# Maxima of an attention unit in six steps of one bank, three banks each for maxima and scores, and new step orders for three engines

**Profile.** How to read it: one execution, slowest core, us unless ns; L and a number is a source line. 1 busy time by engine, 2 the same in 40 slices (tenths; PEclk the granted TensorE clock), 3 DMA queues, 4 the chain that set the end, 5 groups by cost and what they waited for, 6 DMA issues and landing times.

```text
span 134.3 us, 2906 instructions; the slowest of 8 cores (133.1 to 134.3 us)
## 1 busy us (share of the span) xinstructions
PE 127.1 (95%) x1038; PEld 108.7 (81%) x1038; DVE 91.6 (68%) x241; ACT 85.8 (64%) x180; POOL 39.0 (29%) x69
## 2 busy tenths in 40 slices
PE   5996999999999999999999999999999999999972
PEld 4755998989899999999999768877777778777731
DVE  0486989899465668788556677869689688581122
ACT  4116685864641768742588894777687868679930
POOL 3242334559067888300005881000030000000000
PEclk9999999999999999999999996899999999999997
DMA  4999997000000009974860165538720000000002
GB/s 78 181 302 299 267 318 274 0 0 0 2 5 0 0 27 306 278 198 132 211 170 11 34 176 132 132 78 198 153 62 5 0 0 5 0 0 5 0 13 65
DMA packets 6811, 13.82 MB, mean 103 GB/s; under 512 B 1172, under 2 KB 2814, under 8 KB 6670
## 3 DMA queue, kind: packets, MB, share of 16 engines
q1 hardware_dynamic: 6634, 13.62, 37.6%
q10 hardware_dynamic: 164, 0.02, 0.1%
HBM read 7.22 MB, written 1.74 MB: 67 GB/s over the span
## 4 chain that ended last, share of the span: by engine, by line
PE 61%; DVE 14%; DMA 9%; POOL 6%; ACT 3%; issue 3%; SPq 1%; DVEq 0%; ACTq 0%
PE banks L1149 59%; DMA x_tok<-x_dram 4%; DMA W1s<-k_held 2%; DVE actT L996 2%; DMA k_held<-ka 2%; POOL ln L705 1%; POOL ka L835 1%; DVE stats L878 1%; DVE gt L925 1%; DVE zs L935 1%; PE banks L1385 1%; POOL zl L732 1%; POOL qa L835 1%; POOL k L824 1%; POOL ka L834 1%
## 5 line engine op out<-in xcount | busy, mean ns | idle before, releaser
L533 ACT ACTIVATE experts<-banks 128x512 f32<-128x512 f32 x48 | 27.2, 601 | 7.7 <-PE banks L1149 6.9
L1084 DVE TENSOR_REDUCE mx<-banks 128x2 f32<-128x768 f32 x28 | 25.8, 952 | 7.6 <-PE banks L1149 7.5
L611 ACT ACTIVATE sil<-banks,pack 128x384 f32<-128x384 f32 (+1 forms) x32 | 16.7, 526 | 18.3 <-PE banks L1149 18.1
L1149 PE MATMUL banks<-xh,W1s 128*128 128x384 f32 (+1 forms) x128 | 25.6, 321 | 0.3 <-DVE actT L996 0.2
L996 DVE SCALAR_TENSOR_TENSOR actT<-banks,pack,sil 128x384 f32<-128x384 f32 (+1 forms) x32 | 17.3, 549 | 6.8 <-ACT sil L611 6.3
L1149 PE MATMUL banks<-experts,actT 128*128 128x128 f32 x160 | 20.6, 276 | 0.0
L1149 PEld LDWEIGHTS banks<-xh,W1s 128*128 128x128 f32 x128 | 19.5, 190 | 1.2 <-ACT xh L483 0.5
L1149 PEld LDWEIGHTS banks<-experts,actT 128*128 128x128 f32 x160 | 19.5, 191 | 0.2 <-issue 0.2
L1149 PE MATMUL banks<-xl,W1s 128*128 128x384 f32 (+1 forms) x64 | 14.7, 311 | 0.2 <-DVE xl L890 0.2
L981 DVE SCALAR_TENSOR_TENSOR x_tok<-banks,w,x_tok 128x128 f32<-128x128 f32 x40 | 11.8, 345 | 3.7 <-PE banks L1149 2.9
L709 POOL TENSOR_TENSOR W1s<-experts,W1s 128x512 fp32r<-128x512 f32 x7 | 9.1, 1303 | 13.9 <-ACT W1s L475 12.2
(11 more groups left out here) (223 smaller groups left out, 204.4 us busy)
## 6 DMA issues: line engine op xcount, KB each, us to landing
experts<-experts_dram SPq DMA_DIRECT2D x7, 384.0 KB, 12.3
qp<-qp SPq DMA_DIRECT2D x1, 1792.0 KB, 8.5
W1s<-kz SPq DMA_DIRECT2D x2, 624.0 KB
pack<-pack_dram SPq DMA_DIRECT2D x1, 1028.0 KB, 14.9
W1s<-kz SPq DMA_DIRECT2D x2, 432.0 KB
pack<-pack_dram SPq DMA_DIRECT2D x1, 578.5 KB, 9.0
W1s<-k_held SPq DMA_DIRECT2D x4, 144.0 KB
W1s<-kz SPq DMA_DIRECT2D x2, 192.0 KB
```

Of the source, the lines that this page charges most:

```text
L533: S.activation(pT[:, n % 8, :], bank[score_bank(n)[0]], ACT.Exp).then_inc(p_ready, 1)
L611: S.activation(sil[:, u % 2, 0:n], bank[2 * (u % 2)][:, 0:n], ACT.Silu, bias=b1[:, j, e:e + 1]).then_inc(sil_ready, 1)
L1084: V.tensor_reduce(best, scores.rearrange("p (k r n) -> p r k n", k=3, r=2), AX.XY, ALU.max).then_inc(a_used, 1)
L1149: return pe.matmul(o, l, r_, start=first, stop=last, **k)
```

**Starting point.**

| | us |
|---|---|
| median of 3 runs | 136.61 (136.29 to 136.81) |
| profiled execution, its own time | 136.24 |
| span of the slowest core in it (first to last instruction) | 134.3 |
| span of the other cores | 133.1 to 133.9 |
| busy in the span: PE, PEld, ACT, DVE, POOL | 127.1, 108.7, 85.8, 91.6, 39.0 |

**Task.**

```python
# T = 1024 tokens, BLOCK = 64, GBL = 4, H = 16 heads, d = 8
k_str = k[:, :, :Lg].reshape(B, Hn, ns, GBL, d)[:, :, :, -1, :]
...
w = jnp.einsum('bhnqd,bhnkd->bhnqk', fq, fk) * scale + fmask   # strided keys, then the block's own
w = jax.nn.softmax(w, axis=-1)
o1 = jnp.einsum('bhnqk,bhnkd->bhnqd', w, fv).reshape(B, Hn, L, d)
...
return attn_out @ c_proj_w + c_proj_b
...
x = x + _L1_attn_ref(xn, ...) + _L1_ffn_ref(xn, ...)
```

**Patch.** From the second unit on, the maxima of a unit are computed in six steps instead of four, each of one bank with 512 columns: for each of the two tiles, one step for two heads' strided keys, one for the other two heads' strided keys, and one for the local keys of all four heads (two matmuls of 256 columns). VectorE reduces one bank a step, and in N takes the larger of the two partial maxima of each head before it goes on. The maxima use the three banks 0, 1, 2 in turn, the scores the three banks 4, 5, 3, and the last eight score steps five banks. The three step lists are written anew. The first unit's maxima keep their four steps.

```diff
--- before.py
+++ after.py
@@ -86,6 +86,8 @@
 UNITS = HG * PAIRS
 PW = 2 * P
 SETS = 2 * len(PARTS)
+END_SETS = 8
+MAXIMA = 6
 
 MID = CHUNKS[0][1] * P
 FIRST = (("Q", 0, MID), ("K", 0, MID), ("K", MID, TOK), ("Q", MID, OWN))
@@ -98,8 +100,10 @@
 
 LEAD_MB = (6, 7, 4, 5, 6, 7, 4, 2, 5, 7, 7)
 AB = ((0, 1), (2, 3))
-SB = (4, 5)
-END_SB = (1, 3, 4, 5)
+MAX_B = (0, 1, 2)
+FREED = (4, 5)
+SB = (4, 5, 3)
+END_SB = (1, 2, 5, 3, 4)
 UB1, FB1 = (4, 5), (1, 3)
 OB = 7
 
@@ -116,20 +120,22 @@
 
 
 PE_STEPS = steps_of("""
-    A00 A01 A02 A03 V01 A10 M00 A11 S00 A12 S01 A13 S02 S03 A20 S04 A21 S05 M10 P00 P01 P02 A22 S10 A23 S11 W00
-    A30 S12 S13 A31 M20 S14 Y01 P10 S15 A32 S20 A33 S21 S22 P11 P12 S23 A40 S24 A41 M30 W10 S25 A42 S30 S31 A43
-    S32 P20 P21 P22 S33 A50 S34 M40 A51 S35 W20 A52 S40 S41 A53 S42 A60 P30 P31 P32 S43 A61 M50 S44 A62 W30 S45
-    A63 S50 S51 A70 S52 P40 P41 P42 S53 A71 M60 W40 S54 S55 A72 A73 S60 S61 P50 P51 S62 S63 M70 P52 S64 S65 S70
-    W50 S71 S72 P60 P61 P62 S73 S74 S75 T60 P70 P71 U00 P72 F00 T70 X10 F10 F11
+    A00 A01 A02 A03 V01 A10 M00 A11 A12 A13 S00 S01 S02 A14 S03 A15 S04 A20 S05 A21 A22 P00 P01 P02 A23 M10 A24
+    A25 W00 S10 S11 S12 A30 A31 A32 M20 S13 S14 A33 S15 A34 Y01 S20 S21 S22 A35 S23 A40 A41 P10 P11 P12 A42 M30
+    S24 A43 A44 S25 S30 A45 W10 S31 S32 A50 A51 A52 P20 P21 P22 S33 A53 A54 M40 S34 A55 S35 A60 W20 S40 S41 S42
+    A61 S43 A62 A63 M50 P30 P31 P32 A64 S44 A65 S45 S50 A70 W30 S51 S52 S53 A71 A72 M60 P40 P41 P42 A73 A74 S54
+    A75 S55 S60 W40 S61 S62 P50 P51 P52 M70 S63 S64 S65 W50 S70 S71 P60 P61 P62 S72 S73 T60 S74 S75 P70 P71 U00
+    P72 F00 T70 X10 F10 F11
 """)
 ACT_STEPS = steps_of("""
-    M00 V01 S00 S01 S02 S03 S04 S05 M10 O00 S10 S11 S12 S13 M20 S14 S15 S20 S21 S22 O10 S23 S24 M30 S25 S30 S31
-    S32 O20 S33 S34 M40 S35 S40 S41 S42 O30 S43 M50 S44 S45 S50 S51 S52 O40 S53 M60 S54 S55 S60 S61 S62 M70 O50
-    S63 S64 S65 S70 S71 S72 O60 S73 S74 S75 U00 O70 X10
+    M00 V01 S00 S01 S02 S03 S04 S05 O00 M10 S10 S11 S12 M20 S13 S14 S15 S20 S21 S22 S23 O10 M30 S24 S25 S30 S31
+    S32 O20 S33 M40 S34 S35 S40 S41 S42 M50 S43 O30 S44 S45 S50 S51 S52 S53 M60 O40 S54 S55 S60 S61 S62 O50 M70
+    S63 S64 S65 S70 S71 O60 S72 S73 S74 S75 U00 O70 X10
 """)
 DVE_STEPS = steps_of("""
-    A00 A01 A02 A03 N00 A10 A11 A12 A13 N10 A20 A21 A22 A23 N20 W00 A30 A31 A32 Y01 A33 N30 A40 A41 W10 A42 A43
-    N40 A50 A51 A52 W20 A53 A60 N50 A61 A62 W30 A63 A70 N60 A71 W40 A72 A73 N70 W50 T60 F00 T70 X10 F10 F11
+    A00 A01 A02 A03 N00 A10 A11 A12 A13 A14 A15 A20 N10 A21 A22 A23 A24 A25 N20 A30 A31 A32 A33 A34 W00 A35 Y01
+    A40 N30 A41 A42 A43 A44 A45 W10 A50 A51 N40 A52 A53 A54 A55 N50 A60 W20 A61 A62 A63 A64 A65 N60 A70 W30 A71
+    A72 A73 A74 W40 A75 N70 W50 T60 F00 T70 X10 F10 F11
 """)
 ALL_STEPS = EARLY_STEPS + GAP_STEPS + RAMP_STEPS + PE_STEPS
 
@@ -149,10 +155,30 @@
 
 def score_bank(n):
 
-    k = n - UNITS * SETS + 2 * len(END_SB)
-    if k < 0:
-        return SB[n % len(SB)], n - len(SB)
-    return END_SB[k % len(END_SB)], n - len(END_SB) if k >= len(END_SB) - len(SB) else None
+    k = n - UNITS * SETS + END_SETS
+    return SB[n % len(SB)] if k < 0 else END_SB[k % len(END_SB)]
+
+
+def score_bank_last(n):
+
+    return max((k for k in range(n) if score_bank(k) == score_bank(n)), default=None)
+
+
+def maxima_step(g, i):
+
+    return i if g == 0 else STRIPS + MAXIMA * (g - 1) + i
+
+
+def maxima_bank(n):
+
+    return MAX_B[(n - STRIPS) % len(MAX_B)]
+
+
+def maxima_before(n):
+
+    if n < STRIPS:
+        return n - 1
+    return max(n - len(MAX_B) + 1, STRIPS - 1 + (maxima_bank(n) in AB[(STRIPS - 1) % 2]))
 
 
 FILLS = fill_banks()
@@ -264,7 +290,8 @@
         kz0 = sb("kz", [P, GH, KC], F32R)
         kz12 = W1s[:, 0:2 * KE, :].rearrange("p e n -> p (e n)").rearrange("p (k r c) -> p k r c", k=2, r=GH)
         kz = [kz0[:, :, :], kz12[:, 0, :, :], kz12[:, 1, :, :]]
-        mx = sb("mx", [P, 2, 2, GH])
+        mx = sb("mx", [P, 2, 2, 2, GH])
+        best4 = sb("best4", [P, 2, GH])
         nm = sb("nm", [P, 2, 2, GH, 2], F32R)
         rd = sb("rd", [P, 2, 2 * GH])
 
@@ -320,6 +347,7 @@
         k0_ready, split_ready, g_high = sem("k0_ready"), sem("split_ready"), sem("g_high")
         q_out, q_rows, k_out = [sem(f"q_out{c}") for c in range(2)], [sem(f"q_rows{k}") for k in range(1, 4)], [sem(f"k_out{k}") for k in range(2)]
         a_ps, a_used, n_hi, n_ready = sem("a_ps"), sem("a_used"), sem("n_hi"), sem("n_ready")
+        n_top = sem("n_top")
         v_ready, s_ps, p_ready, p_used = sem("v_ready"), sem("s_ps"), sem("p_ready"), sem("p_used")
         on_ready, rd_ready, on_done = sem("on_ready"), sem("rd_ready"), sem("on_done")
         oT_ready, f_ps, out_ready, out_done = sem("oT_ready"), sem("f_ps"), sem("out_ready"), sem("out_done")
@@ -530,7 +558,7 @@
                     act.wait_ge(s_ps, n + 1)
                     if n >= 8:
                         act.wait_ge(p_used, (n - 8) // 2 + 1)
-                    S.activation(pT[:, n % 8, :], bank[score_bank(n)[0]], ACT.Exp).then_inc(p_ready, 1)
+                    S.activation(pT[:, n % 8, :], bank[score_bank(n)], ACT.Exp).then_inc(p_ready, 1)
                 elif kind == "O":
                     act.wait_ge(p_used, len(PARTS) * (g + 1))
                     if g >= 2:
@@ -1074,19 +1102,26 @@
                                     bank[wk.misc()][:, 0:(hi - lo) * D].rearrange("p (t d) -> p t d", d=D),
                                     ALU.add).then_inc(m_used[wk.misc()], 1)
                 elif kind == "A":
-                    tile, n = 2 * (g % PAIRS) + i // 2, 4 * g + i
+                    n = maxima_step(g, i)
                     dve.wait_ge(a_ps, n + 1)
-                    lo, best = AB[n % 2][0], mx[:, g % 2, i // 2, 2 * (i % 2):2 * (i % 2) + 2]
                     if n < STRIPS:
-                        V.tensor_reduce(best, banks[:, lo:lo + 2, 0:KW], AX.X, ALU.max).then_inc(a_used, 1)
+                        lo = AB[n % 2][0]
+                        V.tensor_reduce(mx[:, g % 2, 0, i // 2, 2 * (i % 2):2 * (i % 2) + 2], banks[:, lo:lo + 2, 0:KW],
+                                        AX.X, ALU.max).then_inc(a_used, 1)
+                    elif i % 3 < 2:
+                        V.tensor_reduce(mx[:, g % 2, 0, i // 3, 2 * (i % 3):2 * (i % 3) + 2],
+                                        bank[maxima_bank(n)].rearrange("p (k r n) -> p r k n", k=2, r=2),
+                                        AX.XY, ALU.max).then_inc(a_used, 1)
                     else:
-                        scores = banks[:, lo:lo + 2, :].rearrange("p b n -> p (b n)")[:, 0:3 * PW]
-                        V.tensor_reduce(best, scores.rearrange("p (k r n) -> p r k n", k=3, r=2),
-                                        AX.XY, ALU.max).then_inc(a_used, 1)
+                        V.tensor_reduce(mx[:, g % 2, 1, i // 3, :], bank[maxima_bank(n)].rearrange("p (r n) -> p r n", r=GH),
+                                        AX.X, ALU.max).then_inc(a_used, 1)
                 elif kind == "N":
-                    top4 = mx[:, g % 2, :, :]
+                    top4 = mx[:, g % 2, 0, :, :] if g == 0 else best4[:, :, :]
                     hi, lo = nm[:, g % 2, :, :, 0], nm[:, g % 2, :, :, 1]
-                    dve.wait_ge(a_used, 4 * (g + 1))
+                    dve.wait_ge(a_used, maxima_step(g + 1, 0))
+                    if g:
+                        V.tensor_tensor(top4, mx[:, g % 2, 0, :, :], mx[:, g % 2, 1, :, :], ALU.max).then_inc(n_top, 1)
+                        dve.wait_ge(n_top, g)
                     V.tensor_scalar(hi, top4, -1.0, None, ALU.mult).then_inc(n_hi, 1)
                     dve.wait_ge(n_hi, g + 1)
                     V.scalar_tensor_tensor(out=lo, in0=top4, scalar=-1.0, in1=hi.bitcast(F32),
@@ -1252,7 +1287,7 @@
                 if kind in MISC:
                     if wk.of_bank():
                         pe.wait_ge(m_used[wk.misc()], wk.of_bank())
-                    elif wk.misc() in SB:
+                    elif wk.misc() in FREED:
                         pe.wait_ge(y_used, 2 * E)
                     elif wk.misc() == AB[1][0]:
                         pe.wait_ge(g_sb, 2)
@@ -1276,9 +1311,9 @@
                     last.then_inc(m_ps, 1)
                     values.append((m_used[wk.misc()], wk.of_bank() + 1))
                 elif kind == "A":
-                    n, tile = 4 * g + i, 2 * p + i // 2
+                    n, tile = maxima_step(g, i), 2 * p + (i // 3 if g else i // 2)
                     if n >= 2:
-                        pe.wait_ge(a_used, n - 1)
+                        pe.wait_ge(a_used, maxima_before(n))
                     if n == 1:
                         pe.wait_ge(m_used[AB[1][0]], FILLS_OF[AB[1][0]])
                         pe.wait_ge(xn2T_ready, 2)
@@ -1301,24 +1336,28 @@
                                           k0[rows, keys], False, k == 2, skip_group_check=True)
                         last.then_inc(a_ps, 1)
                         return
```

(38 more changed lines are left out.)

**Estimate beforehand.** TensorE was taken to set the pace in the attention units, its waits reaching the end. 3.9 us off and about 1.5 us given back made minus 2.4 us: 134.2 us, range 132.3 to 136.5.

**Effect.** New time over old: 1.0188, so slower.

The changed kernel takes 138.82 us (median of 4 runs, 138.46 to 140.01), the kernel before 136.71 us beside it: a ratio of 1.0188, 95% interval 1.0143 to 1.0234, so it is slower by about 2.1 us. The profiled execution took 138.46 us.

The account below looks back on a forecast made before the run.

Parts of the forecast that it names:

- I take 3.9 us off, and give back about 1.5 us where VectorE is late or a wait only moves to another place: Attention units: TensorE's waits for exponentials and reduces (3.3 + 0.6 us) mostly go, less 1.5 us given back: minus 2.4 us.
- The step on the score banks: Attention units: a third score bank lets TensorE run further ahead, removing most of its 3.3 us of waits for exponentials.
- the one on the maxima banks: Attention units: a third maxima bank lets TensorE run further ahead, removing most of its 0.6 us of waits for reduces.
- The sizes of VectorE's work: VectorE in the attention units: 685 ns per 512-element reduce, about 0.2 us per combining maximum; some 3.5 us added, mostly inside waiting.
- The rival of the forecast: Attention units: TensorE waits for VectorE, whose added 3.5 us reach the end; about 138.1 us; chance 0.15 for slower.
- The forecast's condition on the orders: Combining maxima lengthen the chain from a unit's last maximum to its first score; covered if M stays well behind the last A.

**Why the prediction was wrong.**

The forecast was 134.2 us, 2.4 us faster; the changed kernel took 138.82 us against 136.71 us.

**The main cause, which the forecast didn't have.** TensorE's new order reaches the first maxima of unit 4 (third head group) about 2.3 us sooner than the old one, and the group's keys aren't there. Only about 0.8 us of this is time saved; some 1.5 us come from the order itself, which puts the value matmuls of unit 1 behind these maxima, where the old one had them ahead. On core 0 the load of the keys is issued at 92.93 us and its data can be used at 98.1 us; TensorE stands still from 95.9 us. All eight cores wait for it, six of them 1.9 to 3.1 us and two about 1 us, and then five of the six run at the lower clock (mean granted 0.50 to 0.64 from 98 to 102 us). With units 4 and 5 on keys already loaded, and everything else of the change in place, the kernel took 134.61 us, 1.3% less than the kernel before; the same edit in the kernel before changed nothing (136.30 against 136.35 us). So this one wait, with what it does to the clock, costs about 4.2 us (138.8 less 134.6) and turns a gain into a loss.

**How the cost divides.** Twelve dummy matmuls in the gap kept the granted clock at 1.00 and gave 136.43 us. So, as an estimate, some 2.4 us of the 4.2 us are the lower clock behind the gap, and some 1.8 us the wait itself. Part of the 2.4 us may be wait too: with the dummies the first maxima of unit 4 began at 98.0 us at the latest, without them at 98.9 us on two cores. The changed kernel's own cores agree: core 7 waited 2.4 us, kept a clock of 1.00 and spanned 134.2 us; core 0 waited 2.2 us, lost the clock and spanned 136.5 us, 2.3 us more. On "HAM oscillation — how this bites in real kernels" of its page "TensorE: Matmul & The Clock Gate", the Trainium skill tells of a matmul kernel that restarts at the lower clock after each wait for a DMA. The windows of core 0 agree: matmuls busy for 1.89 of 4 us, then 0.50 granted; core 7 didn't do so. Since the metric is the slowest of eight cores, one core with a lost clock is enough.

**The step that failed: "I take 3.9 us off, and give back about 1.5 us where VectorE is late or a wait only moves to another place".** The sum has no term for a transfer: the forecast looked only at waits between engines that the trace before showed, and took the keys as present. A transfer that arrives just in time shows no wait. In the kernel before, the first matmul that needs the keys ran 5.3 to 6.4 us behind the issue of their load, and the load took about 5.2 us (4.7 to 5.7) when it was waited for. So the slack was, as an estimate, a tenth of a microsecond on the two tightest cores and about 1 us on most others, while the new order comes to this point some 2.3 us sooner. The issue times and the first use stood in the trace of before. In place of minus 2.4 us the runs showed plus 2.1 us: a gain of 1.8 us without the wait, and 4.2 us lost by it.

**A second share: the next load.** The fourth group's keys are loaded once unit 1's scores are done. These finish sooner now, so that load follows the third group's by 0.8 to 1.4 us instead of 2.1 to 3.3 us. With it held back the keys could be used 4.7 us after their issue instead of 5.1 to 5.2 us, and the kernel took 137.24 us. This is 0.4 to 0.6 us of the lateness; the rest is the earlier demand.

**The step on the score banks held, the one on the maxima banks didn't.** A third score bank and a third maxima bank were to take away 3.3 us of waits for exponentials and 0.6 us for reduces. With the keys out of the way, the weight loads' waits for exponentials fell from 3.3 to 0.8 us, but those for reduces rose from 0.6 to 1.5 us; these 0.9 us come out of the about 1.5 us that the forecast gave back. A wait that it didn't count, for ScalarE's copy of the maxima, fell from 1.7 to 0.3 us. All in all the change is then worth 1.8 us (134.6 against 136.4 us), near the 2.4 us forecast. In these orders, which were written for three score banks, the third one is worth more than the forecast had: put back to two, the same kernel took 140.55 us, 5.9 us more.

**The sizes of VectorE's work held.** 685 ns was estimated for a reduce of 512 elements and 686 ns measured; the combining maximum was put at 200 ns and took 163 ns. The rival of the forecast, that VectorE would become the pace and give about 138 us, names nearly the measured time for a reason that isn't the one: with all of VectorE's work kept and only the keys' wait gone, the kernel is faster than before. It isn't free: TensorE's waits for reduces grew by 0.9 us.

**The forecast's condition on the orders.** It made the gain depend on orders in which the step that turns a unit's maxima into rows is well behind the last of them. With the first maxima of unit 4 moved behind unit 1's value matmuls in TensorE's list alone, the kernel still took 138.54 us (one run of four 135.50 us). There TensorE waited 0.9 us on every core for the last step of unit 3's maxima, which VectorE's list has behind the first maxima of unit 4. The slowest core was slow for another reason: the keys were still late by 1.62 us, and it lost the clock (0.74 and then 0.50 granted over 8 us), while six of the eight cores kept it and spanned 131.3 to 134.2 us.

**What to carry to other kernels.**

Before an order is tightened, list for each transfer its issue, its landing and the first instruction that needs it; a transfer without a wait in the profile may have no slack at all, and the gain up to that point is then lost to it. When one step may wait for a transfer, put work that doesn't need it ahead of that step, and look at every engine's list and not only TensorE's (an order with both lists changed wasn't tried here). Where a wait is put down to an engine, see whether the instruction named had ended long before: here two cores' waits for a transfer went under the name of a reduce. Look at the spans and clocks of all cores first: cores that draw apart pointed here to a stall and a lost clock, and not to an engine with too much to do.

**What the runs showed of the hardware that was not expected.**

- A standstill of about 2 us of TensorE can cost as much again: granted 0.50 from 98 to 102 us and 0.73 from 102 to 106 us on core 0, full again from 106 us. It isn't sure to happen: core 7 of the same execution stood for 2.4 us and kept 1.00, and with the next load held back one core fell to 0.58 behind a wait of 1.57 us while another kept 1.00 behind 2.35 us.
- Dummy matmuls of 2.25 us in a gap of about that length kept the clock at 1.00 on all cores from 94 to 106 us, and took 1.7% off the kernel's time.
- Two loads of 144 KB each from DRAM took 5.1 us from issue to first use (mean of eight cores, 4.7 to 5.7) on a queue that was busy (DMA share 0.79 on core 0), and 4.7 us when no further load followed before they had landed.
